# GpSimd's selections in place of VectorE's minima in the second causal pass, with newly searched orders

## The chip, the cores and the metric

The kernel runs on one core of one Trainium2 chip. The metric is the device time of one launch in microseconds (us), lower is better. The engines are TensorE (PE, matrix products; PEld is its weight load), VectorE (DVE), ScalarE (ACT), GpSimd (POOL) and SyncE (SP, which issues the DMAs here). Each engine runs its own list of instructions in order, and semaphores hold an instruction back until what it needs is there.

## The reference

Sixteen sequences of 250 tokens with 256 features go through five layers: a causal filter over tokens (250 become 251), attention with a mask, a feed-forward net with a quantised hidden layer, attention by distance, and a mixture of experts that routes to 8 experts. Each attention has 16 heads of 16 features. What the change touches is the mask of the first attention:

```
keep_col = cols % 4 != 3
mask = tril(ones(T, T)) * keep_col          # a token sees earlier ones, and no column 3, 7, 11, ...
att = q @ k.T / sqrt(16);  att = where(mask == 0, -inf, att);  y = softmax(att) @ v
```

## The kernel before, in words

A batch is one sequence. Its work is cut into stages with short names. The letter f stands for the masked attention, g for the attention by distance. `tok_s` and `tok_h` are the filter; `f_q`, `f_k`, `f_w` project queries, keys and values; `f_a0` to `f_a5` compute scores once, with the mask added, to find each row's maximum (VectorE reduces them); `f_m` turns the maxima into a row that a small DMA writes into the stacked queries `f.Q`; `f_b0` to `f_b7` compute the scores again, two heads a stage, keys on the partitions, now with the maximum subtracted. ScalarE takes their exponential into `fpr` (L730). The causal mask of this second pass is VectorE's work: a minimum with the tensor `causal`, which holds 0 where a key is later than the query and a huge number elsewhere (L1235). `f_v0` and `f_v1` multiply by the values (L850), eight heads each, `f_n0`, `f_n1`, `f_u`, `f_o` normalise and project, `f_t2`, `ff_a0` to `ff_a3` and `ff_b` are the feed-forward net.

In the second attention `g_s`, `g_y`, `g_t` normalise and transpose, `g_q`, `g_k`, `g_w` project, `g_p` on GpSimd (L620, L622) and `g_sqq` on ScalarE square keys and queries, and `g_sq` sums the squares. ScalarE and VectorE split these sums into a high part and a rest (`nh_`, L706, and `nl_`, L1200), and four small DMAs on SyncE write them into the stacked `g.Q` and `g.K` (L547, L548). `g_a0` to `g_a7` then find the nearest distance (VectorE's minima, L1223), `g_near` and `g_c0` to `g_c7` spread it, `g_b0` to `g_b7` compute distances again, ScalarE takes their logarithm (L747), half of it as an exponent (`g_d`, L750), VectorE shifts (L1245), and ScalarE takes the exponential (`g_e`, L753). `g_v`, `g_n`, `g_u`, `g_o`, `g_t2` follow, then the experts: `moe0`, `moe1`, `route`, `count`, `out`.

The table `PLAN` lists for every engine the stages of one turn in the order in which it runs them, each with a lag: in turn t the engine works on batch t minus lag. Turns 0 to 2 fill the pipeline, a loop on the chip runs turns 3 to 15 (13 turns with all stages), turns 16 to 18 empty it. The table `WARM` puts zero products (products of the zero tensor `spare`, 128 rows by 512 columns, that nobody reads) ahead of a stage of TensorE in one of the turns outside the loop; `BUSY` has three more such counts for turn 0, the last of them behind the first `f_k`.

Three things outside the tables set the order as well. The general results of TensorE take turns in three PSUM banks, the scores (`f_a`, `f_b`, `g_a`, `g_b`) in two double banks, `f_v` and `g_v` have one bank alone; a stage waits until what stood in its bank has been read. SyncE issues its DMAs in one queue. And a `g_v1` can only start when ScalarE has emptied the bank of the `f_v0` or `f_v1` before it.

Of the kernel before, what the change touches and what calls it, by code (L numbers as in the profile page):

```python
# [57 lines left out]
HUGE = 1e38  # L58
# [18 lines left out]
    "gpsimd": [("g_p", 3), ("g_r", 3), ("f_r", 1)],  # L77
# [3 lines left out]
               ("g_b6", 3), ("tok_s", 0), ("g_d6", 3), ("g_q", 2), ("g_sqq", 2), ("g_b7", 3), ("g_k", 2),  # L81
               ("g_e4", 3), ("g_d7", 3), ("f_b4", 1), ("g_e5", 3), ("g_e6", 3), ("f_b5", 1), ("g_sq", 2),
               ("g_e7", 3), ("f_v0", 1), ("tok_h", 0), ("f_b6", 1), ("f_b7", 1), ("g_v1", 3), ("f_t", 0),
               ("f_v1", 1), ("g_u", 3), ("g_b0", 2), ("f_q", 0), ("f_u", 1), ("g_o", 3), ("f_k", 0), ("g_b1", 2),
# [1283 lines left out]
```

## Time and profile before

| | |
|---|---|
| median of 3 runs | 1032.77 us (1031.97 to 1033.67) |
| the profiled execution | 1034.79 us, of which the profile's span is 1032.5 us |
| TensorE (PE) busy | 975.6 us, 94% of the span |
| VectorE (DVE) busy | 839.4 us, 81% |
| ScalarE (ACT) busy | 719.6 us, 70% |
| GpSimd (POOL) busy | 85.5 us, 8% |
| VectorE's minima in the second pass (L1235) | 88.3 us in 128 instructions |
| zero products out of `WARM` in banks (L869) | 44.5 us in 172 instructions |

Busy time is the sum of an engine's instructions. For TensorE it covers the time in which a product runs through the array, so neighbours overlap, and "busy" hides short gaps; the distance from one start to the next says more. The profiled execution was 2.0 us longer than the median, all in a span that the views below measure.

### The profile page before, as it was taken

Reading aid. Unit: us, or ns where it says so; the run is one execution under the profiler, and the core shown is the slowest. Engines: PE = TensorE matmul, PEld = TensorE weight load, DVE = VectorE, ACT = ScalarE, POOL = GpSimd, SP = SyncE. Lnnn points to the kernel's source line nnn. Section 1 sums busy time; section 2 is a strip of 40 time slices with the busy share of each in tenths; the row PEclk is TensorE's granted clock in tenths of the full one; section 3 lists DMA queues with packets and bytes.
Section 4 is the critical chain, followed back from the end, with each engine's and each line's share of the span. In section 5 each row is a group of like instructions: output and inputs, shape, how many; then the busy total and the mean of one; then the engine's idle time right before and its main releaser. Section 6 shows DMA issues by size and latency. Waiting matters only on the chain.

```text
span 1032.5 us, 24481 instructions
## 1 busy us (share of the span) xinstructions
PE 975.6 (94%) x8391; PEld 758.4 (73%) x8391; DVE 839.4 (81%) x1844; ACT 719.6 (70%) x1249; POOL 85.5 (8%) x94
## 2 busy tenths in 40 slices
...
GB/s 89 192 52 9 64 6 44 41 32 50 32 36 45 32 30 44 28 32 51 32 46 36 31 41 42 20 37 45 32 50 32 31 50 32 12 33 11 33 11 10
DMA packets 45867, 40.68 MB, mean 39 GB/s; under 512 B 6642, under 2 KB 45580, under 8 KB 45836
## 3 DMA queue, kind: packets, MB, share of 16 engines
...
q8 instruction: 18, 0.29, 0.1%
...
## 4 chain that ended last, share of the span: by engine, by line
PE 46%; DVE 18%; issue 14%; ACT 14%; DMA 4%; SPq 3%; DVEq 0%; ACTq 0%
PE bank L1036 11%; PE bank L813 4%; PE pair L959 4%; PE bank L822 4%; PE bank L850 4%; ACT gpr L747 3%; DMA g_K<-nl_ 3%; DVE g_ext L1223 3%; PE bank L1013 2%; ACT gpr L753 2%; PE pair L947 2%; ACT fpr L730 2%; PE pair L998 2%; ACT gpr L750 2%; DVE gpr L1245 2%
## 5 line engine op out<-in xcount | busy, mean ns | idle before, releaser
L1245 DVE SCALAR_TENSOR_TENSOR gpr<-gpr,bank 128x1004 f32<-128x1004 f32 x128 | 150.4, 1195 | 49.5 <-PE bank L987 47.5
L747 ACT ACTIVATE gpr<-pair 128x1004 f32<-128x1004 f32 x128 | 128.5, 1004 | 73.8 <-PE pair L998 73.6
L1223 DVE TENSOR_REDUCE g_ext<-pair 128x4 f32<-128x1004 f32 x128 | 151.4, 1194 | 9.8 <-PE pair L959 9.7
L753 ACT ACTIVATE gpr<-gpr 128x1004 f32<-128x1004 f32 x128 | 128.6, 1031 | 3.0 <-DVE gpr L1245 3.0
L750 ACT ACTIVATE gpr<-gpr 128x1004 f32<-128x1004 f32 x128 | 130.5, 1031 | 0.1
L1036 PE MATMUL bank<-f_yt,w 128*128 128x251 f32 x512 | 121.4, 382 | 0.2 <-ACT f_yt L663 0.2
L730 ACT ACTIVATE fpr<-pair 96x760 f32<-96x760 f32 x128 | 98.7, 787 | 12.8 <-PE pair L981 12.8
L1036 PEld LDWEIGHTS bank<-f_yt,w 128*128 128x128 f32 x512 | 92.4, 190 | 9.2 <-ACT f_yt L663 0.7
L1235 DVE TENSOR_TENSOR fpr<-fpr,causal 96x508 f32<-96x508 f32 x128 | 88.3, 700 | 6.0 <-ACT fpr L730 6.0
L776 ACT ACTIVATE h<-bank,col 128x251 fp8e4<-128x251 f32 x128 | 53.4, 469 | 42.4 <-PE bank L1036 40.5
L998 PE MATMUL pair<-g_Q,g_K 128*128 128x251 f16 x512 | 76.3, 272 | 5.2 <-ACT gpr L747 3.9
L959 PE MATMUL pair<-g_K,g_Q 128*128 128x251 f16 x512 | 76.1, 272 | 4.7 <-DMA g_K<-nl_ 4.5
L850 PE MATMUL bank<-gpr,g_V 128*32 128x251 f32 (+1 forms) x1024 | 61.2, 377 | 7.2 <-ACT f_pv L737 5.9
L1215 DVE TENSOR_REDUCE f_ext<-pair 128x4 f32<-128x768 f32 x64 | 59.6, 952 | 9.3 <-PE pair L948 7.2
L998 PEld LDWEIGHTS pair<-g_Q,g_K 128*128 128x128 f16 x512 | 47.3, 98 | 25.7 <-ACT gpr L747 8.0
L959 PEld LDWEIGHTS pair<-g_K,g_Q 128*128 128x128 f16 x512 | 47.3, 98 | 18.9 <-issue 10.0
L615 POOL TENSOR_TENSOR g_hb<-g_h,row_go 128x512 f32<-128x512 f32 x16 | 20.8, 1300 | 482.7 <-DVE res L1318 482.7
L869 PE MATMUL bank<-spare 128*128 128x512 bf16 x172 | 44.5, 390 | 9.8 <-DVE gpr L1245 3.3
L987 PE MATMUL bank<-near,head_row 128*128 128x251 f16 x256 | 48.5, 273 | 4.8 <-ACT h L776 2.4
L850 PEld LDWEIGHTS bank<-gpr,g_V 128*32 128x32 f32 (+1 forms) x1024 | 31.0, 109 | 28.7 <-ACT f_pv L737 8.5
L981 PE MATMUL pair<-f_Q,f_K 128*96 128x254 f16 x256 | 52.0, 272 | 0.0
L737 ACT ACTIVATE f_pv<-bank 128x508 f32<-128x508 f32 x32 | 19.1, 596 | 46.5 <-PE bank L850 46.2
...
## 6 DMA issues: line engine op xcount, KB each, us to landing
f_Q<-f_qh SPq DMA_DIRECT2D x32, 128.0 KB, 3.4
f_K<-f_kh SPq DMA_DIRECT2D x32, 128.0 KB, 3.8
g_Q<-g_qh SPq DMA_DIRECT2D x32, 128.0 KB, 3.4
g_K<-g_kh SPq DMA_DIRECT2D x32, 128.0 KB, 3.8
xs<-in_x SPq DMA_DIRECT2D x16, 128.0 KB
f_Q<-f_ql SPq DMA_DIRECT2D x16, 128.0 KB, 4.3
f_K<-f_kl SPq DMA_DIRECT2D x16, 128.0 KB, 4.4
g_Q<-g_ql SPq DMA_DIRECT2D x16, 128.0 KB, 4.3
```

The lines of the kernel that those rows point to most:

```text
L730: ac.activation(fpr[:, slot:slot + 2, :], sco.bank(stage)[0:KEPT, :, 0:TS + TS1], ACT.Exp, scale=HD ** -0.5).then_inc(f_exp.sem, 1)
L747: ac.activation(slots, sco.bank(stage)[:, :, 0:2 * T], ACT.Ln).then_inc(g_log.sem, 1)
L750: ac.activation(slots, slots, ACT.Exp, scale=0.5).then_inc(g_dist.sem, 1)
L753: ac.activation(slots, slots, ACT.Exp, scale=-1.0).then_inc(sg.pr.sem, 1)
L850: mm = pe.matmul(*args, start=(m == 0), stop=(m == 1), tile_position=(0, 32 * c), skip_group_check=True)
L959: mm = pe.matmul(sco.bank(stage)[:, k, n * T:(n + 1) * T], g.Q[:, h, n * P:(n + 1) * P], g.K[:, h, 0:T], start=True, stop=True)
L998: mm = pe.matmul(sco.bank(stage)[:, n, k * T:(k + 1) * T], g.K[:, h, n * P:(n + 1) * P], g.Q[:, h, 0:T], start=True, stop=True)
L1036: mm = pe.matmul(gen.bank(stage)[:, n * TP:n * TP + T], w1[:, m, (2 * k + n) * P:(2 * k + n + 1) * P], f.yt2[:, m, 0:T], start=(m == 0), s ...
L1215: ve.tensor_reduce(f.ext[:, 1, h:h + 4].rearrange("p (j a) -> p j a", j=2), bank[:, :, 0:4 * KEPT].rearrange("p j (a c) -> p j a c", a=2), ...
L1223: ve.tensor_reduce(g.ext[:, :, 2 * n2:2 * n2 + 2].rearrange("p k j -> p j k"), sco.bank(stage)[:, :, 0:2 * T].rearrange("p h (k t) -> p h ...
L1235: ve.tensor_tensor(t, t, causal[:, None, :].to_broadcast([KEPT, 2, TS]), ALU.min).then_inc(sf.pr.sem, 1)
L1245: ve.scalar_tensor_tensor(t, t, CLOSEST, shift[:, None, 0:2 * T].to_broadcast([P, 2, 2 * T]), ALU.max, ALU.subtract).then_inc(g_shift.sem, 1)
```

## The change

1. The mask of the second pass moves from VectorE to GpSimd. VectorE's minima (L1235), the tensors `causal` and `mask_k` and the product that made them go. GpSimd has eight new stages, `f_x0` to `f_x7`, one behind each exponential: four selections (`affine_select`, which keeps an element where a linear function of its indices is not negative and writes 0 elsewhere), for each of two heads one over 2 blocks of 96 columns and one over 2 blocks of 32. `f_v` waits for `f_masked`, which these raise. The score tiles change their layout so that the diagonal blocks lie side by side, 382 columns in place of 380 for each head.
2. The order of the stages on all engines is new (`PLAN`), and so are the counts of zero products (`WARM`).
3. The first batch's input is issued by ScalarE's queue at the very start, and no longer by SyncE's between the filter's taps and its weights.
4. `BUSY[2]`, the zero products behind the first `f_k`, goes from 26 to 38.

The core of the diff, with one line for the tables:

```diff
-BUSY = (22, 15, 26)
+BUSY = (22, 15, 38)
...
-    "gpsimd": [("g_p", 3), ("g_r", 3), ("f_r", 1)],
+    "gpsimd": [("f_x3", 1), ("f_x4", 1), ("f_x5", 1), ("f_x6", 1), ("f_x7", 1), ("g_r", 2), ("f_r", 0),
+               ("f_x0", 0), ("f_x1", 0), ("f_x2", 0), ("g_p", 1)],
...
-    (18, "g_v1"): 24, (18, "g_n0"): 4, (18, "g_u"): 4, (18, "g_o"): 2, (18, "g_t2"): 15, (18, "moe0"): 2,
+    (18, "g_v1"): 22, (18, "g_n0"): 4, (18, "g_u"): 4, (18, "g_o"): 2, (18, "g_t2"): 15, (18, "moe0"): 2,
...
-                    sp.dma_start(xs[:, 0, :], x[bass.ds(i, 1), 0:P, :].rearrange("o p d -> (o p) d")).then_inc(x_in.sem, 16)
-                    sp.dma_start(xs[0:TIN - P, 1, :], x[bass.ds(i, 1), P:TIN, :].rearrange("o p d -> (o p) d")).then_inc(x_in.sem, 16)
                     if first(b):
                         load_filter()
                         load_others()
+                    else:
+                        sp.dma_start(xs[:, 0, :], ...
...
+                if stage.startswith("f_x"):
+                    n2 = int(stage[3:])
+                    slot = 2 * n2 % NPF
+                    po.wait_ge(sf.pr.sem, sf.pr.at(b, n2 + 1))
+                    settled(po)
+                    for h in range(2):
+                        blocks = fpr[:, slot + h, 0:2 * P].rearrange("p (n t) -> p n t", n=2)
+                        for base, step_, t in ((0, 1, blocks[:, :, 0:KEPT]), (2, 3, blocks[:, :, KEPT:P])):
+                            ins = po.affine_select(out=t, in_=t, compare_op=ALU.is_ge, fill=0.0, base=base,
+                                                   pattern=[[0, 2], [step_, t.shape[2]]], channel_multiplier=-1)
+                    ins.then_inc(f_masked.sem, 1)
...
         def _(ac):
+            ac.dma_start(xs[:, 0, :], x[0:1, 0:P, :].rearrange("o p d -> (o p) d")).then_inc(x_in.sem, 16)
+            ac.dma_start(xs[0:TIN - P, 1, :], x[0:1, P:TIN, :].rearrange("o p d -> (o p) d")).then_inc(x_in.sem, 16)
...
-                        pe.matmul(o[:, 0:TS1], f.K[:, h, P:P + KEPT], f.Q[:, h, P:TS], start=True, stop=True)
-                        mm = pe.matmul(o[:, TS1:TS1 + TS], f.K[:, h, 0:KEPT], f.Q[:, h, 0:TS], start=True, stop=True)
+                        pe.matmul(o[:, P:TW], f.K[:, h, 0:KEPT], f.Q[:, h, 0:TS], start=True, stop=True)
+                        mm = pe.matmul(o[:, 0:P], f.K[:, h, P:P + KEPT], f.Q[:, h, P:TP], start=True, stop=True)
...
-                    pe.wait_ge(sig.pr.sem, sig.pr.at(b, 4 * n4 + 4))
+                    if layer is f:
+                        pe.wait_ge(f_masked.sem, f_masked.at(b, 4 * n4 + 4))
+                    else:
+                        pe.wait_ge(sg.pr.sem, sg.pr.at(b, 4 * n4 + 4))
...
-                    t = fpr[:, 2 * n2 % NPF:2 * n2 % NPF + 2, 0:TS]
-                    ve.wait_ge(f_exp.sem, f_exp.at(b, n2 + 1))
-                    ve.tensor_tensor(t, t, causal[:, None, :].to_broadcast([KEPT, 2, TS]), ALU.min).then_inc(sf.pr.sem, 1)
```

Three places show how the new order moves work. The first is TensorE in the loop, from `g_sq` (the sums of squares, bank<-sq,heads_of) to the first `g_a` (pair<-g_K,g_Q). Before:

```order
L926 MATMUL bank<-sq,heads_of 32x125 x2
L813 MATMUL bank<-wg_v,g_yt 128x256 x4
...
L981 MATMUL pair<-f_Q,f_K 96x254
...
L850 MATMUL bank<-gpr,g_V 32x251 x16
...
L831 MATMUL bank<-ident,f_y 128x128 x4
...
L959 MATMUL pair<-g_K,g_Q 128x251 x4
```

And in the changed kernel, whose lines are numbered some ten higher:

```order
L933 MATMUL bank<-sq,heads_of 32x125 x2
...
L988 MATMUL pair<-f_Q,f_K 96x128
...
L859 MATMUL bank<-fpr,f_V 32x254 x4
L859 MATMUL bank<-fpr,f_V 32x126 x4
...
L859 MATMUL bank<-gpr,g_V 32x251 x16
...
L966 MATMUL pair<-g_K,g_Q 128x251 x4
...
L840 MATMUL bank<-ident,f_y 128x128 x4
```

The projection `g_w` (bank<-wg_v,g_yt) and the transposition `f_t` (bank<-ident,f_y) stood between the two and stand behind the first `g_a` now; `f_v0` (bank<-fpr,f_V) has come in between. `g_w` itself is now far down, behind `g_t2`.

The second place is ScalarE between the high part of the keys (`g_kh`) and the high part of the sums (`nh_`). Before:

```order
L645 ACTIVATE g_kh<-bank,colk 128x251 x2
L753 ACTIVATE gpr<-gpr 128x1004
L750 ACTIVATE gpr<-gpr 128x1004
...
L730 ACTIVATE fpr<-pair 96x760
L753 ACTIVATE gpr<-gpr 128x1004 x2
...
L730 ACTIVATE fpr<-pair 96x760
L706 ACTIVATE nh_<-bank,nscale 64x126
```

And now:

```order
L654 ACTIVATE g_kh<-bank,colk 128x251 x2
L762 ACTIVATE gpr<-gpr 128x1004
...
L739 ACTIVATE fpr<-pair 96x764
L759 ACTIVATE gpr<-gpr 128x1004
L762 ACTIVATE gpr<-gpr 128x1004
...
L739 ACTIVATE fpr<-pair 96x764
...
L739 ACTIVATE fpr<-pair 96x764
L715 ACTIVATE nh_<-bank,nscale 64x126
```

One exponential of the second attention (`g_e`, L753 before) has moved behind `nh_`, and one of the first attention (L730 before) has come ahead of it.

The third place is TensorE in turn 1, at the first `f_m` (bank<-ident,f_ext), which follows the last `f_a` (mask_q). Before:

```order
L948 MATMUL pair<-mask_q,sorted_ident 128x96
L869 MATMUL bank<-spare 128x512 x4
L970 MATMUL bank<-ident,f_ext 16x128 x2
L869 MATMUL pair<-spare 128x512 x10
L980 MATMUL pair<-f_Q,f_K 96x126
```

And now:

```order
L955 MATMUL pair<-mask_q,sorted_ident 128x96
L889 MATMUL bank<-toep,xs 128x160
L892 MATMUL bank<-toep,xs 128x123
L889 MATMUL bank<-toep,xs 128x160
L892 MATMUL bank<-toep,xs 128x123
L977 MATMUL bank<-ident,f_ext 16x128 x2
L878 MATMUL pair<-spare 128x512 x10
```

The filter of batch 1 (`tok_s`, bank<-toep,xs) stands ahead of `f_m` now; before it came after six stages of `f_b` and `f_w`.

## Rows read from the trace of the kernel before

**Rows 1.** Two stretches of one turn: length, busy PE, PEld, DVE, ACT, POOL.

```profile
374.48:397.08 22.60, 21.72 (x217) 16.50 (x217) 18.75 (x42) 22.12 (x37) 3.47 (x3) 1.00 0.21 36
397.08:431.95 34.87, 34.35 (x290) 28.87 (x290) 32.55 (x73) 22.57 (x43) 1.27 (x1) 1.00 0.18 38
```

**Rows 2.** The first stretch again, VectorE's minima (L1235) alone.

```profile
374.48:397.08 22.60, 5.38 (x8) 1.00 0.21 36
```

**Rows 3.** TensorE in time (start, length, instruction, idle before) in that turn.

```profile
371.15 0.38 PE L970 MATMUL bank<-ident,f_ext 128*16 128x128 f32 x2
...
371.84 0.39 PE L987 MATMUL bank<-near,head_row 128*128 128x251 f16 x2
...
391.17 1.99 PE L813 MATMUL bank<-wg_v,g_yt 128*128 128x256 f32 x8
393.00 0.22 PE L980 MATMUL pair<-f_Q,f_K 128*96 128x126 f16 x1
...
397.08 0.60 PE L959 MATMUL pair<-g_K,g_Q 128*128 128x251 f16 x4 [0.32 <-DMA g_K<-nl_]
...
412.01 0.60 PE L831 MATMUL bank<-ident,g_y 128*128 128x128 f32 x4
412.45 0.59 PE L959 MATMUL pair<-g_K,g_Q 128*128 128x251 f16 x4
413.27 0.60 PE L998 MATMUL pair<-g_Q,g_K 128*128 128x251 f16 x4 [0.23 <-ACT gpr L747]
413.83 1.15 PE L1053 MATMUL bank<-weg,g_yt 128*128 128x264 f32 x4
415.08 0.60 PE L998 MATMUL pair<-g_Q,g_K 128*128 128x251 f16 x4
...
415.95 1.06 PE L1053 MATMUL bank<-weg,g_yt 128*128 128x264 f32 x4
416.85 0.60 PE L831 MATMUL bank<-ident,f_y 128*128 128x128 f32 x4
```

**Rows 4.** ScalarE in time, the first stretch.

```profile
377.47 0.28 ACT L635 ACTIVATE g_inverse<-g_mean_var,epsc 128x2 f32<-128x2 f32 x1
...
387.77 1.04 ACT L750 ACTIVATE gpr<-gpr 128x1004 f32<-128x1004 f32 x1
388.70 0.79 ACT L730 ACTIVATE fpr<-pair 96x760 f32<-96x760 f32 x1
389.38 1.96 ACT L753 ACTIVATE gpr<-gpr 128x1004 f32<-128x1004 f32 x2
...
391.93 0.75 ACT L706 ACTIVATE nh_<-bank,nscale 64x126 f16<-64x126 f32 x2
```

**Rows 5.** GpSimd in time: selections of the setup, and an addition in the loop.

```profile
4.66 0.29 POOL L580 TENSOR_SCALAR_AFFINE_SELECT ident<-ident 128x128 f32<-128x128 f32 x1 [0.23 <-POOL mask_k L576]
...
5.60 0.56 POOL L583 TENSOR_SCALAR_AFFINE_SELECT mask_q<-mask_q 128x96 bf16<-128x96 bf16 x1
...
376.25 1.27 POOL L611 TENSOR_TENSOR f_hb<-f_h,row_fo 128x512 f32<-128x512 f32 x1 [9.42 <-DVE g_h L1279]
```

**Rows 6.** VectorE in time, the minimum that starts beside that addition.

```profile
377.21 0.85 DVE L1235 TENSOR_TENSOR fpr<-fpr,causal 96x508 f32<-96x508 f32 x1
```

**Rows 7.** TensorE in time, turn 0 behind the first `f_k`.

```profile
27.04 5.78 PE L788 MATMUL bank<-spare 128*128 128x512 bf16 x26
...
35.73 0.24 PE L941 MATMUL pair<-f_K,f_Q 96*128 96x96 f16 x1 [2.86 <-DMA f_K<-f_kl]
```

**Rows 8.** The stretch of the first `f_a`: behind POOL's busy time the granted clock.

```profile
35.70:42.20 6.50, 6.22 (x58) 5.30 (x59) 3.83 (x5) 0.00 (x0) 0.00 (x0) 0.50 1.03 356
```

**Rows 9.** SyncE's queue in time: the second batch's input.

```profile
33.67 0.53 SPq L505 DMA_DIRECT2D xs<-in_x  x1
```

**Rows 10.** DMA issues from 30 to 45 us: size and us to landing.

```profile
row_b<-in_b_b SPq DMA_DIRECT2D x1, 128.0 KB, 9.6
```

**Rows 11.** TensorE in time, the first `g_c2` of turn 18.

```profile
991.42 3.17 PE L869 MATMUL bank<-spare 128*128 128x512 bf16 x7 [1.76 <-DVE gpr L1245]
```

More of the change, by code:

```diff
@@ L53 @@
 TOKEN_HALVES = ((0, 126), (126, T))
+TW = TS + P
 ROWM = 3 * HD
@@ L57 @@
 NEG = -1e30
-HUGE = 1e38
 PLAN = {
@@ L76 @@
              ("f_q", 0), ("f_k", 0), ("f_ql", 0), ("f_kl", 0), ("out", 3)],
-    "gpsimd": [("g_p", 3), ("g_r", 3), ("f_r", 1)],
[3 rows of a table removed]
[L81 to L84, printed above, removed]
[14 rows of a table removed]
-               ("g_d3", 3), ("ff_b", 2), ("g_s", 2), ("f_b0", 1), ("f_w", 1), ("g_y", 2), ("f_b1", 1),
[6 rows of a table removed]
[8 rows of a table added]
+               ("g_u", 3), ("g_o", 3), ("f_q", 0), ("f_u", 1), ("f_k", 0), ("g_b1", 2), ("g_d0", 2), ("g_d1", 2),
[15 rows of a table added]
+               ("g_d5", 3), ("g_d6", 3), ("g_q", 2), ("g_k", 2), ("tok_h", 0), ("f_w", 1), ("g_d7", 3),
[3 rows of a table added]
+               ("moe1", 3), ("g_m", 2), ("route", 3), ("count", 3)],
 }
 WARM = {
[8 rows of a table removed]
[7 rows of a table added]
     (18, "count"): 6}
@@ L298, in build @@
         NPF, NPG = 12, 12
-        fpr = sb("fpr", [KEPT, NPF, TS + TS1])
+        fpr = sb("fpr", [KEPT, NPF, TW])
         gpr = sb("gpr", [P, NPG, 2 * T])
@@ L361, in build @@
         f_h2b = signal("f_out16", 1)
+        f_masked = signal("f_masked", NH // 2)
         g_stack = signal("g_stack", 10, 16)
@@ L388, in build @@
         sco.readers = {
-            **{f"f_a{n}": (f_ext, n + 1) for n in range(6)}, **{f"f_b{n}": (f_exp, n + 1) for n in range(8)},
+            **{f"f_a{n}": (f_ext, n + 1) for n in range(6)}, **{f"f_b{n}": (sf.pr, n + 1) for n in range(8)},
             **{f"g_a{n}": (g_ext, n + 1) for n in range(8)}, **{f"g_b{n}": (g_log, n + 1) for n in range(8)}}
         val.readers = {f"{h}_v{n}": (s.pv, n + 1) for h, s in (("f", sf), ("g", sg)) for n in range(2)}
-        SMALL = 26
+        SMALL = 23
         settles = sem("settles")
@@ L575, in _ @@
             step(po.memset(ones[:], 1.0))
-            step(po.memset(mask_k[:], HUGE))
             settle()
@@ L584, in _ @@
                                   pattern=[[-4, P // 4], [-1, 3]], channel_multiplier=1))
-            for t, base, pattern in ((mask_k[:, 0:KEPT], 0, [[4, P // 4], [1, 3]]), (mask_k[:, KEPT:P], 3, [[4, P // 4]])):
-                step(po.affine_select(out=t, in_=t, compare_op=ALU.is_ge, fill=0.0, base=base,
-                                      pattern=pattern, channel_multiplier=-1))
             step(po.affine_select(out=tri[:], in_=tri[:], compare_op=ALU.is_ge, fill=0.0, base=0,
@@ L729, in _ @@
                     await_result(ac, stage, b)
-                    ac.activation(fpr[:, slot:slot + 2, :], sco.bank(stage)[0:KEPT, :, 0:TS + TS1], ACT.Exp, scale=HD ** -0.5).then_inc(f_exp.sem, 1)
+                    ac.activation(fpr[:, slot:slot + 2, :], sco.bank(stage)[0:KEPT, :, 0:TW], ACT.Exp, scale=HD ** -0.5).then_inc(sf.pr.sem, 1)
                 if stage[0:3] in ("f_v", "g_v"):
@@ L910, in _ @@
                     keep_busy(busy_after)
-                    if stage == "f_k" and first(b):
-                        pe.matmul(banks[3][0:KEPT, 0:P], sorted_ident[:, 0:KEPT], mask_k[:, :], start=True, stop=True).then_inc(pre_pe, 1)
                 if stage in ("f_w", "g_w"):
```

15 lines of the change are left out of this document (4 added, 11 removed), and 60 rows, old and new, of tables (PLAN, WARM).

## Prediction

> **What bounds the kernel now.** Thirteen of the nineteen turns run in the loop, so I read one turn first: the table of windows, split where engines change places, then the timelines of TensorE and ScalarE inside it, then the two ends of the program. The windows [rows 1] cut a turn of 57.47 us at two points: TensorE's first `f_b`, right behind `ff_b` (374.48), and the first `g_a` (397.08). In the first stretch of 22.60 us ScalarE is busy for 22.12, in the second of 34.87 VectorE for 32.55 and TensorE for 34.35. So the stretches have different owners, and VectorE's 81% of the page is a mean over both.
>
> What owns the first stretch is a chain. `ff_b` ends, VectorE adds and takes statistics, and ScalarE starts `g_s` at 377.47, 2.99 us into it. From there ScalarE works through its list until `nh_` is done at 391.93 + 0.75 = 392.68 [rows 4]: 15.21 us with hardly a gap. The rest of `nh_`, four DMAs in SyncE's queue and their landing take 4.40 us, and TensorE's `g_a0` waits for them: its row names the DMA g_K<-nl_ [rows 3]. TensorE waits little by this row (0.32 us) because it had other products to do meanwhile, `g_w` and `f_t` among them.
>
> In the second stretch TensorE nearly fills the time; three rows show what it waits for. From 412.45 to 413.27 a `g_a` of four products takes 0.82 us, where four transpositions took 0.44; the next row names ScalarE's logarithm (L747). `moe0` takes 415.08 - 413.83 = 1.25 us with the `g_b` behind it held back, `moe1` 416.85 - 415.95 = 0.90 [rows 3]. That is 0.38 + 0.35 = 0.73 us of waits.
>
> **VectorE's minima go.** They are 5.38 us a turn, and all eight lie in the first stretch [rows 2], where ScalarE is the owner. On ScalarE's chain they stand nowhere: `g_s` waits for the statistics, and no minimum stands ahead of those. So removing them is worth nothing by itself, and I cost it at 0; it would be worth something if VectorE were late for `nl_` or the rest of the keys, which rows 4 give no room for, since ScalarE has no gaps in which it would wait for VectorE.
>
> **ScalarE's order.** Between `g_s` and `nh_` the new list has the same work but for four instructions: one `g_d` and one `g_e` fewer, two exponentials of `f_b` more. A step of the first kind lasts 388.70 - 387.77 = 0.93 us, one of the second 389.38 - 388.70 = 0.68 [rows 4]. The chain becomes 2 x 0.68 - 2 x 0.93 = 0.50 us shorter. What hides nothing: `nh_` still stands behind all of it, and the 2.99 and 4.40 us at both ends stay.
>
> **TensorE's order.** The new list takes `g_w` (393.00 - 391.17 = 1.83 us) and `f_t` (0.44, as the four transpositions at 412.01) out of the first stretch and puts them into the second, and takes `f_m` and `g_b5` (371.84 - 371.15 = 0.69 us together) the other way [rows 3]. In the first stretch TensorE's time was filler under ScalarE's chain; `f_v0` comes forward inside the same stretch, and the filler that leaves becomes waiting ahead of `g_a0`. In the second stretch, which TensorE nearly fills, 1.83 + 0.44 - 0.69 = 1.58 us are added. Against that, the new order puts `g_w` and `moe0` between the `g_b` that stood close together, so I let both waits of 0.73 us go. It also makes two: `f_t` now stands right behind `g_a0` and needs ScalarE's `tok_h`, which comes behind an exponential, and VectorE's `count` follows `route` with nothing between. No row shows them; from 0 to 0.3 us a turn, and I take 0.1, near the small gaps that are left in rows 3. The turn: 57.47 - 0.50 + 1.58 - 0.73 + 0.10 = 57.92, 0.45 us more; in 13 turns +5.8 us.
>
> **GpSimd's selections.** Each pair of heads has four, of 192 and 64 elements a partition, 128 on average. The setup shows 0.29 us for 128 elements in one run and 0.56 us for 96 in runs of three [rows 5]. The new patterns run on unbroken, so I take 0.29, or 1.2 us a pair and 9.3 us a turn on an engine that was idle for 52 of 57 us; the dear end is 0.75 each, 3 us a pair, 24 us a turn. TensorE's `f_v0` waits for the fourth pair now, and behind it in TensorE's queue stand `f_b7`, `g_v1` and `g_a0`. In GpSimd's own list `g_p`, which `g_sq` needs, stands behind the third pair, whose exponential ScalarE has done before it starts on `g_q`. `g_v1` also waits for ScalarE to do `nh_`, two `g_e` (0.75 and 1.96 us, rows 4) and to empty `f_v0`'s bank. Under that, some 0.9 us of lateness of `f_v0` is hidden by my estimate, so 1.2 us a pair costs 0, and pairs of over 2 us start to cost. The two columns more in each score tile are 1% of `f_b` and cost nothing that shows.
>
> **The start.** TensorE waits 2.86 us for a DMA behind the 26 zero products, which run at 0.22 us each [rows 7], and the stretch that follows has a granted clock of 0.50, which is 1.2 of 2.4 GHz [rows 8]. Twelve more products fill 2.6 us of the wait, so the clock should stay at its upper level, and the 6.5 us of `f_a` shrink; to no less than what VectorE's maxima need, so by 2 us, 3.2 at most. The input's move takes two issues of some 0.4 us (the row of a later one has 0.53 [rows 9]) off SyncE's queue ahead of the weights: up to 0.7 us. But `tok_s` of batch 1 now stands ahead of the first `f_m`. Its input is issued at 33.67 [rows 9] behind the feed-forward weights, and 128 KB issued just before it took 9.6 us [rows 10]: it lands at 43.3 or later, or 42.6 with the queue 0.7 us ahead, after `f_a` ends even now. TensorE idles there, and may fall to the lower clock again. What comes back is that `tok_s` is then out of the way of `f_b`. I take -1 us for the whole start, between -3 and +2.
>
> **The end.** In turn 18 seven zero products stand ahead of `g_c2` and take 3.17 us at the lower clock, after a wait of 1.76 us [rows 11]. Now there are five, 0.42 us each: -0.85 us; and by the new rotation of banks `g_c2` waits for VectorE's first shift and not the second, up to 1.1 us earlier. I take -1.4, between 0 and -2.5.
>
> **The sum.** +5.8 - 1.0 - 1.4 = +3.4 us: 1038.2 us against the profiled execution's 1034.79 (a span of 1032.5 and 2.3 around it), and 1036 against the median of 1032.77, which is 2.0 under the profiled one.
>
> **Rivals.** *The second stretch closes up* (0.30). VectorE's list was searched anew with less to do, and TensorE's 0.52 us of idle time in the second stretch [rows 1] might go beyond what I allow, with no new wait. Then the turn is 57.82 - 0.52 = 57.30, -2.2 us in 13 turns, and with both ends 1028; 1025 if the ends give their best. For it: VectorE is 93% busy there and any slack helps. Against: none of the minima was there [rows 2], and 1.58 us of TensorE's work come in. It decides if TensorE's second stretch stays under 35.6 us.
>
> *It balances* (0.18): about 0.2 us a turn, taken back by the ends; 1031 to 1035.
>
> *The selections are late* (0.10). At 3 us a pair `f_v0` comes 1.8 us later, of which 0.9 are hidden: 0.9 us on `g_a0`, 12 us in 13 turns, 1048. It decides from 2 us a pair. For it speaks the row of 0.56 us, against it that its pattern is broken into threes. A minimum that started beside GpSimd's addition took 0.85 us [rows 6], where the mean of the eight is 0.67 [rows 2], so the two engines do meet: the addition ended at 377.52 [rows 5]. The Trainium skill (SBUF — State Buffer, on the two separate sides of SBUF) has it that VectorE and GpSimd share a port pair as an exclusive lock, and that an operation of VectorE with two SBUF inputs and a GpSimd operation that reads SBUF block each other wholly. By that rule the minimum would have waited 0.31 us and selections would wait for VectorE's two-input operations as well; the trace shows 0.18. With the minima gone few such operations are left in the first stretch, so I leave the chance small.
>
> *The zero products don't hold the clock*: the start gives 2 us less, 1038; part of the forecast's own range.
>
> **How the numbers follow.** The forecast has 0.42, its own range 1034.9 to 1046, the upper end being no wait gone (0.73 x 13 = 9.5 us). This kernel's runs can't tell less than 0.2%, about 2.1 us, from nothing. Slower by more: 0.42 + 0.10 = 0.52; within: 0.18; faster: 0.30. The range from 1026 to 1046 leaves out the best of the first rival and the late selections.
>
> **What would show it.** Right: the loop's turn at 57.6 to 58.3 us; TensorE idle for about 2 us ahead of `g_a0`, put down to the DMA g_K<-nl_; the second stretch (first `g_a` to next `ff_b`'s end) near 36 us; VectorE 5 us less busy and only in the first stretch; pairs of selections near 1.2 us; a clock of 1.0 in the first `f_a`, and then a wait for xs. Wrong: a turn under 57.3 us, or selections that `f_v0` waits for by more than a few tenths.

## The result, and the profile after

The changed kernel takes 1037.03 us (median of 12 runs, 1035.01 to 1039.02); the kernel before took 1033.47 in the same session (12 runs, 1031.36 to 1036.85). The ratio is 1.0031 with a 95% interval of 1.0020 to 1.0041, so the change costs 2.1 to 4.2 us. The profiled execution after lasted 1035.73 us with a span of 1034.0; before, 1034.79 and 1032.5.

The two stretches of one loop turn, cut as before at the end of `ff_b` and at the first `g_a` (columns as in [rows 1]):

```profile
374.17:396.34 22.17, 20.00 (x213) 15.02 (x210) 14.18 (x33) 21.74 (x36) 10.63 (x31) 1.00 0.22 37
396.34:431.83 35.49, 35.40 (x301) 30.34 (x298) 32.53 (x74) 23.06 (x43) 2.44 (x6) 1.00 0.18 37
```

Against [rows 1] the first stretch is 0.43 us shorter and VectorE 4.57 us less busy in it (18.75 to 14.18); the second is 0.6 us longer, and TensorE is busy in all but 0.09 us of it. The turn went from 57.48 to 57.63 us, a mean over the 13 loop turns. TensorE in time shows where its order changed (start, length, instruction, idle before):

```profile
394.50 1.91 PE L859 MATMUL bank<-gpr,g_V 128*32 128x251 f32 x32 [1.40 <-ACT f_pv L746]
396.34 0.60 PE L966 MATMUL pair<-g_K,g_Q 128*128 128x251 f16 x4
...
412.64 1.89 PE L822 MATMUL bank<-wg_v,g_yt 128*128 128x256 f32 x8
414.37 0.59 PE L1005 MATMUL pair<-g_Q,g_K 128*128 128x251 f16 x4
414.80 1.06 PE L1063 MATMUL bank<-weg,g_yt 128*128 128x264 f32 x4
415.69 0.59 PE L1005 MATMUL pair<-g_Q,g_K 128*128 128x251 f16 x4
...
416.99 1.13 PE L1063 MATMUL bank<-weg,g_yt 128*128 128x264 f32 x4
417.96 0.59 PE L1005 MATMUL pair<-g_Q,g_K 128*128 128x251 f16 x4
```

`g_w` (412.64) takes 1.73 us of the second stretch to the next start. `moe0` now takes 415.69 - 414.80 = 0.89 us instead of 1.25 [rows 3], so its wait is gone. The hole that `g_w` and `f_t` left lies ahead of `g_v1` (394.50), not ahead of `g_a0`. ScalarE in the same stretch, from the start of `g_s` on, shows what `g_v1` waited for:

```profile
377.43 0.30 ACT L644 ACTIVATE g_inverse<-g_mean_var,epsc 128x2 f32<-128x2 f32 x1
...
391.22 0.75 ACT L715 ACTIVATE nh_<-bank,nscale 64x126 f16<-64x126 f32 x2
391.87 1.96 ACT L762 ACTIVATE gpr<-gpr 128x1004 f32<-128x1004 f32 x2
393.85 0.59 ACT L746 ACTIVATE f_pv<-bank 128x508 f32<-128x508 f32 x1
```

`g_v1` needs the last two `g_e` (391.87) and the bank that `f_pv` empties, which stands behind them. VectorE's addition for `g_w` has moved too. In the second stretch it now stands in the middle of VectorE's list:

```profile
397.01 1.21 DVE L1233 TENSOR_REDUCE g_ext<-pair 128x4 f32<-128x1004 f32 x1
...
415.45 0.74 DVE L1158 TENSOR_SCALAR f_y<-f_hb,f_mean_var,f_inverse 128x256 f32<-128x256 f32 x2
416.10 0.75 DVE L1202 TENSOR_TENSOR g_V<-bank,row_gv 128x256 f32<-128x256 f32 x2
416.76 0.41 DVE L1283 TENSOR_TENSOR z<-bank,row_be 128x256 f32<-128x256 f32 x1
```

It holds the list for 416.76 - 416.10 = 0.66 us. GpSimd's selections in that turn:

```profile
380.67 3.21 POOL L611 TENSOR_SCALAR_AFFINE_SELECT fpr<-fpr 96x192 f32<-96x192 f32 x12 [3.10 <-ACT fpr L739]
387.39 1.16 POOL L627 TENSOR_TENSOR sq<-g_kh,g_kl 128x512 f32<-128x512 f16 x1 [3.51 <-DVE g_kl L1196]
388.63 1.04 POOL L629 TENSOR_TENSOR sq<-sq 128x512 f32<-128x512 f32 x1
389.62 3.21 POOL L611 TENSOR_SCALAR_AFFINE_SELECT fpr<-fpr 96x192 f32<-96x192 f32 x12
395.30 2.27 POOL L611 TENSOR_SCALAR_AFFINE_SELECT fpr<-fpr 96x192 f32<-96x192 f32 x8 [2.46 <-ACT fpr L739]
```

Three pairs take 3.21 us, 1.07 a pair (1.2 forecast). Outside the loop, three rows of TensorE: the start, turn 16, and the end.

```profile
34.34 0.20 PE L948 MATMUL pair<-f_K,f_Q 96*128 96x96 f16 x1 [0.35 <-DMA f_K<-f_kl]
...
43.43 0.90 PE L889 MATMUL bank<-toep,xs 128*128 128x160 f32 x2 [3.57 <-DMA xs<-in_x]
...
926.83 1.24 PE L878 MATMUL pair<-spare 128*128 128x512 bf16 x5 [2.38 <-DVE g_ext L1233]
...
994.27 1.25 PE L878 MATMUL bank<-spare 128*128 128x512 bf16 x5 [1.10 <-DVE gpr L1245]
```

The first `f_a` waits 0.35 us instead of 2.86 [rows 7]. The clock over it (us, TensorE busy, granted clock, DMA share, GB/s) held, and fell in the wait behind it:

```profile
34.00:36.00 2.00, 1.40 (x24) 1.00 1.08 346
36.00:38.00 2.00, 1.66 (x25) 1.00 1.10 380
43.00:46.00 3.00, 2.57 (x10) 0.50 0.00 1
```

Split at the ends of `ff_b`, the profiled executions of all kernels compare like this (us, worked out from TensorE's timelines and the spans; the rows below the second are the experiments; each ratio, as a 95% interval, is to the runs of before in its own session):

| kernel | to the first `ff_b` end | turn 2 | 13 loop turns (mean) | turn 16 | last `ff_b` to the end | median, ratio to before |
|---|---|---|---|---|---|---|
| before | 90.91 | 53.66 | 747.20 (57.48) | 55.02 | 85.70 | 1033.47 |
| after | 89.81 | 53.88 | 749.14 (57.63) | 56.81 | 84.37 | 1037.03, 1.0020 to 1.0041 |
| e_mask | 89.90 | 52.92 | 745.09 (57.31) | 54.60 | 84.19 | 1030.31, 0.9947 to 0.9976 |
| e_nomask | 90.92 | 52.76 | 745.27 (57.33) | 54.61 | 85.75 | 1029.63, 0.9941 to 0.9970 |
| e_mask_start | 91.14 | 53.14 | 746.89 (57.45) | 54.59 | 84.34 | 1029.06, 0.9939 to 0.9966 |
| e_oldstart | 89.43 | 54.19 | 749.64 (57.66) | 58.56 | 84.07 | 1035.73, 1.0012 to 1.0033 |
| e_gw | 89.31 | 53.88 | 757.45 (58.27) | 57.88 | 84.29 | 1046.34, 1.0107 to 1.0139 |
| e_gwv | 89.75 | 56.01 | 745.02 (57.31) | 57.30 | 83.23 | 1034.08, 0.9991 to 1.0010 |
| e_short | 89.80 | 53.89 | 741.52 (57.04) | 56.83 | 84.28 | 1027.93, 0.9931 to 0.9958 |
| e_twice | 96.25 | 56.80 | 770.17 (59.24) | 60.01 | 84.29 | 1070.64, 1.0342 to 1.0369 |
| e_tok | 89.55 | 53.88 | 750.53 (57.73) | 58.49 | 85.13 | 1039.93, 1.0044 to 1.0070 |
| e_tok2 | 87.80 | 55.00 | 773.37 (59.49) | 58.08 | 84.34 | 1064.70, 1.0281 to 1.0317 |
| e_w16 | 91.36 | 53.88 | 749.22 (57.63) | 55.52 | 86.02 | 1037.48, 1.0019 to 1.0042 |

Before to after the parts give -1.1, +0.2, +1.9, +1.8 and -1.3: +1.5 us of span. The ratio of the times says +3.2 (2.1 to 4.2). Three of the parts differ by over 1 us between executions whose code there is the same: the first part (after and e_w16), the last (after and e_w16, e_mask and e_nomask) and turn 16 (after and e_oldstart). They are compared at equal clocks further down. The loop's mean does not move by more than 0.03 us where its code is the same, but for e_mask_start, one of whose turns took 58.94 us and most of the others 57.3.

### The profile page after: what moved, and what is told of

Same layout as the page of the kernel before. It is cut to its first block, busy times and chain, and to the rows that moved or that the text cites. A ratio compares the mean times of both kernels' runs of the same rounds, so it can differ in the third digit from the quotient of the medians.

```text
span 1034.0 us, 24945 instructions
## 1 busy us (share of the span) xinstructions
PE 960.4 (93%) x8372; PEld 756.7 (73%) x8394; DVE 765.5 (74%) x1714; ACT 721.4 (70%) x1249; POOL 217.2 (21%) x603
## 4 chain that ended last, share of the span: by engine, by line
PE 59%; ACT 16%; DVE 12%; issue 8%; DMA 2%; SPq 1%; DVEq 0%; ACTq 0%
PE bank L1046 11%; PE bank L822 10%; PE bank L831 8%; PE pair L966 5%; ACT fpr L739 4%; PE bank L840 4%; ACT gpr L762 4%; PE pair L1005 3%; PE bank L859 3%; PE bank L1063 3%; PE bank L1023 2%; ACT gpr L759 2%; DVE gpr L1245 2%; PE pair L954 2%; PE bank L994 1%
## 5 line engine op out<-in xcount | busy, mean ns | idle before, releaser
L611 POOL TENSOR_SCALAR_AFFINE_SELECT fpr<-fpr 96x192 f32<-96x192 f32 (+1 forms) x512 | 133.5, 297 | 120.8 <-ACT fpr L739 116.3
L739 ACT ACTIVATE fpr<-pair 96x764 f32<-96x764 f32 x128 | 99.1, 805 | 8.3 <-PE pair L988 8.0
L618 POOL TENSOR_TENSOR f_hb<-f_h,row_fo 128x512 f32<-128x512 f32 x16 | 20.6, 1288 | 205.8 <-DVE g_h L1279 197.6
L1005 PEld LDWEIGHTS pair<-g_Q,g_K 128*128 128x128 f16 x512 | 49.9, 98 | 15.0 <-ACT gpr L756 0.6
L987 PE MATMUL pair<-f_Q,f_K 128*96 128x254 f16 x256 | 56.1, 280 | 4.8 <-ACT fpr L739 3.6
L644 ACT ACTIVATE g_inverse<-g_mean_var,epsc 128x2 f32<-128x2 f32 x32 | 9.5, 296 | 72.0 <-DVE g_mean_var L1143 70.4
L859 PE MATMUL bank<-fpr,f_V 96*32 96x254 f32 (+1 forms) x1024 | 47.8, 327 | 0.3 <-DVE f_V L1202 0.2
```

What stands on the lines that cost most here:

```text
L611: ins = po.affine_select(out=t, in_=t, compare_op=ALU.is_ge, fill=0.0, base=base, pattern=[[0, 2], [step_, t.shape[2]]], channel_multiplie ...
L739: ac.activation(fpr[:, slot:slot + 2, :], sco.bank(stage)[0:KEPT, :, 0:TW], ACT.Exp, scale=HD ** -0.5).then_inc(sf.pr.sem, 1)
L859: mm = pe.matmul(*args, start=(m == 0), stop=(m == 1), tile_position=(0, 32 * c), skip_group_check=True)
L1005: mm = pe.matmul(sco.bank(stage)[:, n, k * T:(k + 1) * T], g.K[:, h, n * P:(n + 1) * P], g.Q[:, h, 0:T], start=True, stop=True)
```

## The experiments

**e_mask: the masks' move alone**, in the orders of before.

```
-    ve.tensor_tensor(t, t, causal[:, None, :].to_broadcast([KEPT, 2, TS]), ALU.min).then_inc(sf.pr.sem, 1)
+    po.affine_select(out=t, in_=t, compare_op=ALU.is_ge, fill=0.0, base=base, ...)   # stages f_x0 to f_x7
     PLAN, WARM, BUSY and the first input: as before, without VectorE's f_b
```

> The kernel before with one thing of the change alone: GpSimd's selections in place of VectorE's minima, with the layout that they need; orders, zero products and the first input stay as before. Theory (the minima lay in a stretch that ScalarE's list and the DMAs hold, so taking them away is worth nothing): a loop turn of 57.4 to 57.6 us against 57.47, VectorE 5.4 us less busy a turn, time within 2 us of the kernel before (ratio 0.998 to 1.002). Rival 1 (VectorE's relief shortens the first stretch): turn 57.0 or less, 1027 us or less. Rival 2 (the selections come later than the minima did): turn 57.9 or more, 1040 us or more, with TensorE's f_v0 or f_v1 waiting for GpSimd.

Faster: 1030.31 us, a ratio of 0.9947 to 0.9976, and a loop turn of 57.31 us, between the theory and rival 1. One turn (the same columns as above):

```profile
372.21:394.65 22.44, 21.64 (x217) 16.55 (x217) 14.71 (x35) 21.95 (x37) 11.13 (x33) 1.00 0.21 37
394.65:429.51 34.86, 34.35 (x290) 28.86 (x291) 32.39 (x72) 22.62 (x43) 1.88 (x4) 1.00 0.18 38
```

The first stretch is 0.16 us shorter than in [rows 1], the second the same. Neither theory in full: the relief of VectorE is small in the loop, but not nothing.

**e_nomask: no mask at all**, to see whether the selections cost anything.

```
-    pe.wait_ge(f_masked.sem, f_masked.at(b, 4 * n4 + 4))     # e_mask without its stages f_x
+    pe.wait_ge(sf.pr.sem, sf.pr.at(b, 4 * n4 + 4))
```

> The kernel before with the causal mask of the second pass left out altogether: the layout that the selections need, but neither minima nor selections. Theory (the selections are hidden in full, and what the masks' move is worth is all VectorE's relief): loop turn 57.25 to 57.32 us against 57.30 with the selections, time 1029 to 1031.5 us. Rival (the selections still cost something, as waits of f_v0 or f_v1): turn 57.2 or less, 1028 us or less.

1029.63 us; the loop turn is 57.31 to 57.33 us in both. So the selections are hidden in full, and the rival is out. Its start and its end happen to be those of before to within 0.05 us, which leaves VectorE's relief by itself: -0.9 us in turn 2, -1.9 in the loop, -0.4 in turn 16, together -3.2.

**e_twice: every selection twice.**

```
+    for again in range(2):
         ... the four selections of a pair ...
         ins.then_inc(f_masked.sem, 1)
+        if again == 0: po.wait_ge(f_masked.sem, f_masked.at(b, 2 * n2 + 1))
```

> The kernel after with every selection done twice on the same values, the second set of four behind the first by a signal of GpSimd: some 2.2 us a pair instead of 1.06. Theory (one set is hidden, with under a microsecond to spare for f_v0 and more for f_v1; from about 2 us a pair the last pairs are late): f_v0 still within 0.7 us of its place, f_v1 waits 1.0 to 1.5 us for the last pair, turn 58.1 to 59.1 against 57.62, time 1044 to 1060 us. Rival 1 (GpSimd's work lies far from the path): turn 57.6 to 57.7, time within 2 us of after. Rival 2 (the selections hold VectorE up by sharing its way to the memory): VectorE's instructions of the first stretch longer by over 10%, and a loss of over 2 us a turn, 1068 us or more.

1070.64 us and a loop turn of 59.24, both dearer than expected. Of the 33.5 us that the span grew over after, 21.0 lie in the loop; the rest is in the turns outside it (6.4 ahead of the first `ff_b` end) and was not followed. TensorE's waits over eight turns (line, released by, us in total, times, longest), and one turn:

```profile
PE bank L863 <- POOL fpr L612: 17.8, 16, 1.4
```

```profile
390.04:412.21 22.17, 20.06 (x213) 15.04 (x210) 14.19 (x32) 21.75 (x36) 15.85 (x52) 1.00 0.22 37
412.21:449.29 37.08, 35.45 (x301) 30.36 (x298) 32.63 (x74) 23.08 (x43) 5.50 (x17) 1.00 0.17 35
```

The place was as expected: `f_v0` and `f_v1` wait for GpSimd, 17.8 us in 16 waits, the longest 1.4; the first stretch keeps its 22.17 us, since `f_v0`'s lateness is covered, and the second grows by 1.6, since nothing covers `f_v1`'s. VectorE's busy time in the first stretch is 14.19 us against 14.18 in after, with GpSimd busy for 15.85 against 10.63, so rival 2 is out, although the time lies where it put it. The rule of the Trainium skill that the prediction weighed (SBUF — State Buffer, on the two separate sides of SBUF) names, among others, VectorE's operations with two SBUF inputs. The minima were such; with them gone few are left that meet the selections, so these rows agree with the rule but hardly test it.

**e_gw: `g_w` back into the hole of the first stretch.**

```
 tensor: ("f_b7", 1), +("g_w", 2), ("g_v1", 3), ("g_a0", 2), ...  ("g_t2", 3), -("g_w", 2), ("g_b2", 2)
 vector: ("g_a0", 2), +("g_w", 2), ("g_n0", 3), ...               ("f_z", 1), -("g_w", 2), ("moe0", 3)
```

> The kernel after with the second layer's value projection g_w moved out of the second stretch of the turn to just ahead of g_v1, where TensorE waits 1.40 us for ScalarE (VectorE's part of it goes right behind the first g_a). Theory (the second stretch is TensorE's own, 35.46 us without a wait, and g_w's 1.73 us there is what the change added; in the first stretch it lies in the wait): first stretch 22.17 to at most 22.6 us, second 33.7 to 34.9, turn 56.3 to 57.2 against 57.62, turn 16 shorter by up to 1.8 us, time 1018 to 1031 us. Rival (VectorE holds the second stretch with 32.5 us of work, or the other rotation of the banks brings new waits): turn 57.5 or more, time within 2 us of after.

Slower, 1046.34 us; the theory fell. One turn, and what TensorE waits for over eight turns:

```profile
376.42:398.91 22.49, 21.72 (x220) 16.45 (x218) 14.50 (x34) 21.74 (x36) 10.89 (x32) 1.00 0.22 37
398.91:434.67 35.76, 34.20 (x293) 28.76 (x290) 32.34 (x73) 23.02 (x43) 2.16 (x5) 1.00 0.18 36
```

```profile
PE bank L1023 <- DVE g_V L1202: 6.0, 8, 0.7
PE bank L1063 <- ACT g_yt L672: 4.7, 8, 0.6
```

TensorE has 1.2 us less to do in the second stretch, and the stretch is 0.3 us longer. TensorE now waits where it never waited in after: 0.75 us a turn for VectorE to empty `g_w`'s bank, and 0.6 for ScalarE's `g_yt` ahead of `moe0`. The latter follows VectorE's second `g_y` (that of the experts), which starts 12.66 us after the first `g_a` instead of 12.03, with the 0.66 us of `g_V` ahead of it. So what was taken off one engine came back as waits for two others. The edit is not a clean test of TensorE's part: the addition stands behind the first `g_a` in VectorE's list, and `g_w`'s bank stays taken until it is done.

**e_gwv: `g_w` off both engines' second stretch.** VectorE adds into a staging tile in its idle time ahead of `f_y`, in the first stretch, and GpSimd copies it.

```
-    ve.tensor_tensor(layer.V[:, k, :, 0:HD], bank, bv, ALU.add)              # behind g_v1's eviction
+    ve.tensor_tensor(vstage[:], bank, row["gv"], ALU.add).then_inc(g_staged.sem, 1)
+    po.tensor_copy(g.V[:, :, :, 0:HD], vstage[...]).then_inc(sg.v.sem, 1)    # behind f_x7
```

> The kernel after with g_w ahead of g_v1 on TensorE, as in the run that moved g_w alone, and VectorE's addition for it (0.66 us) no longer in the second stretch: VectorE adds into a staging tile in its 3.2 us of idle time ahead of f_y, and GpSimd copies that tile to its place after its last selections. Theory (formed from the run that moved g_w alone: the second stretch is held from two sides, by TensorE's 35.46 us without a wait and by VectorE's list, about 34.2 us from the first g_a reduction on, with 0.66 us more where g_V's addition stands in it; taking g_w off TensorE alone therefore gains nothing): second stretch 34.6 to 35.1 us against 35.75 there and 35.46 in after, first stretch 22.3 to 22.6, turn 57.0 to 57.6, time 1026 to 1037 us. Rival 1 (the other rotation of the banks holds the second stretch): second stretch 35.5 or more, turn 57.9 or more. Rival 2 (TensorE's order alone is the bound, and VectorE has room): second stretch 34.0 or less.

```profile
374.98:397.48 22.50, 21.72 (x220) 16.46 (x217) 15.18 (x35) 21.77 (x36) 10.93 (x32) 1.00 0.22 37
397.48:432.29 34.81, 34.00 (x292) 28.77 (x289) 31.67 (x71) 23.02 (x43) 2.77 (x6) 1.00 0.19 37
```

The second stretch is 34.81 us, inside the 34.6 to 35.1 of the theory; rival 1 wanted 35.5 or more, rival 2 34.0 or less. One wait of e_gw stays and the other is gone (eight turns):

```profile
PE bank L1071 <- ACT g_yt L680: 4.8, 8, 0.6
```

So of the 0.95 us by which this stretch is shorter than that of e_gw, 0.75 are the wait for `g_w`'s bank, which the earlier addition empties sooner. How much VectorE's shorter list gives by itself, and how much the bank, is not told apart. The turn is 57.31. The time, 1034.08, is no better than that of before, since turns 2 and 16 are 2 us longer than there.

**e_short: ScalarE's list made shorter.** Two of its exponentials do a quarter of their columns; the rest is left out.

```
+    some = slots[:, :, 0:T // 2] if n2 in (4, 5) else slots
-    ac.activation(slots, slots, ACT.Exp, scale=-1.0)
+    ac.activation(some, some, ACT.Exp, scale=-1.0)
```

> The kernel after with two of ScalarE's exponentials of the first stretch, g_e4 and g_e5, cut to a quarter of their columns (2 x 125 instead of 2 x 502; the rest of these two pairs is left without its exponential). Theory (ScalarE's list with the transfers behind it sets the first stretch, and TensorE's 1.40 us wait ahead of g_v1 is a wait for it): ScalarE 1.2 to 1.3 us less busy in the first stretch, first stretch 20.9 to 21.6 us against 22.17, second stretch 35.46 as before, turn 56.3 to 57.1, time 1020 to 1030 us. Rival (TensorE's or VectorE's own order holds the first stretch nearly as long): first stretch 21.9 to 22.2, time within 3 us of after's 1037.

```profile
372.10:393.92 21.82, 20.07 (x212) 15.06 (x210) 14.37 (x34) 20.65 (x37) 10.86 (x32) 1.00 0.22 38
```

The turn (57.04) and the time (1027.93 us) lie where the theory had them, but not by its way: ScalarE is 1.09 us less busy and the first stretch only 0.35 shorter, and 0.3 us of the turn's gain lie in the second, which the theory left as it was. ScalarE's own timeline there shows where the rest went:

```profile
385.21 0.80 ACT L739 ACTIVATE fpr<-pair 96x764 f32<-96x764 f32 x1 [0.64 <-PE pair L989]
```

The exponential of `f_b3` now waits 0.64 us for TensorE, which had run `tok_h` first. So this stretch, too, is held from two sides: ScalarE's list, and TensorE's order 0.35 us behind it. For the first stretch the result lies between theory and rival.

**e_mask_start and e_oldstart: the start's three edits**, put into e_mask, and taken out of after.

```
-BUSY = (22, 15, 26)                                       e_oldstart: the other way round
+BUSY = (22, 15, 38)
+ac.dma_start(xs[:, 0, :], x[0:1, 0:P, :] ...)             # in place of SyncE's two
```

> The kernel before with the masks on GpSimd, as run already, and the start of the change: 38 zero products instead of 26 ahead of the first f_a, and the first input on ScalarE's queue; the orders stay as before. Theory (the start's items hold the clock in the first f_a and bring the loads forward): first f_a at clock 1.0, first ff_b end 87.5 to 89.0 us against 89.9, loop turn 57.3 as without them, time 1027.5 to 1029.5 us against 1030.3. Rival (what the first f_a gain is waited for again, by the loads or by the next step): first ff_b end 89.5 to 90.2, time within 1 us of 1030.3.

1029.06 us against e_mask's 1030.31; the intervals overlap, so this pair can't be told apart. The first `ff_b` ends at 91.14 us, later than theory and rival had it. In this profile everything up to the zero products came late: they began at 28.47 us, in e_mask's at 25.71, with a granted clock of 0.51 from 11 to 16 us against 1.00. Counted from the zero products the first `ff_b` ends after 62.67 us, against 64.19 in e_mask, 63.87 in before and 63.60 in e_nomask. So in the orders of before, where no `tok_s` stands ahead of `f_m`, the edits gain 0.9 to 1.5 us by the traces, and the clock ahead of them hid it.

> The kernel after with the start of before: 26 zero products ahead of the first f_a and the first input on the sync queue; the orders of after stay. Theory (in after's orders the second input is waited for ahead of f_b0, so that what the start's items gain in the first f_a is mostly waited out): first ff_b end 89.5 to 90.6 us against 89.81, loop turn 57.62 as in after, time 1036.5 to 1038 us against 1037.0. Rival (the items are worth the 2.7 us that their own rows gave): first ff_b end 92 us or more, time 1039 us or more.

1035.73 us against after's 1037.03, again overlapping, and the first `ff_b` ends at 89.43, just below the theory's range, where it ended at 89.81 with the edits. The rows say why nothing is lost. Without the twelve products the clock falls, as forecast:

```profile
36.00:38.00 2.00, 1.65 (x16) 0.67 1.11 381
38.00:40.00 2.00, 1.91 (x21) 0.50 1.00 390
```

but `tok_s` starts when its input lands:

```profile
43.47 0.90 PE L886 MATMUL bank<-toep,xs 128*128 128x160 f32 x2 [2.76 <-DMA xs<-in_x]
```

43.47 here, 43.43 in after. A faster `f_a` makes that wait 3.57 us instead of 2.76, and that is all it does. This run shows one thing more. Turn 16, whose code is that of after, took 58.56 us instead of 56.81, since the clock fell there:

```profile
927.11 2.35 PE L875 MATMUL pair<-spare 128*128 128x512 bf16 x6 [2.15 <-DVE g_ext L1230]
```

From 925 to 930 us the granted clock is 0.75 here and 1.00 in after.

**e_tok and e_tok2: that wait off the first batch's path.**

```
 tensor, e_tok:   ("f_m", 1), ("tok_s", 0), ("g_v0", 3), ...           # f_m ahead of tok_s
 tensor, e_tok2:  ("f_m", 1), ("g_v0", 3), ... ("g_c6", 3), ("tok_s", 0), ("g_q", 2)
 scalar, e_tok2:  ... ("f_b2", 1), ("tok_s", 0), ("g_d6", 3)
```

> The kernel after with TensorE's f_m ahead of tok_s instead of behind it, so that f_m of the first batch no longer stands behind the 3.57 us wait for the second input. Theory (that wait is on the start's path): f_m from 45.5 us to 41 to 42 us, f_b0 of the first batch from 49.0 to 45 to 47 us, first ff_b end from 89.8 to 86.5 to 88 us, loop turn unchanged at 57.6, time 1033.5 to 1035 us. Rival (another load or signal holds the first batch, or tok_s is then late for its own readers): first ff_b end within 0.5 us of 89.8, time within 1 us of after.

1039.93 us, as neither had it. The edit was badly chosen: `f_m` came forward to 40.86, but `tok_s` still stood ahead of `f_b0` with its wait, and the first `ff_b` ended only 0.26 us earlier. The loop turn became 0.10 us longer, not followed further, and turn 16 took 58.49 us, with the same six products at 2.12 us.

> The kernel after with tok_s behind f_m, f_b0 to f_b2, g_t and g_c6 on TensorE and behind f_b2 on ScalarE, instead of ahead of f_m; with f_m alone moved ahead of it, tok_s still stood ahead of f_b0 with its wait for the second input and the zero products behind it ran at 1.2 GHz. Theory (that wait and the low clock behind it cost the first batch some 4 us): f_b0 of the first batch at 44 to 45.5 us instead of 49.0, first ff_b end 86 to 88 us against 89.81, loop turn 57.5 to 57.8, time 1032 to 1036 us. Rival (the first batch is held by another chain further on): first ff_b end 89 us or more, time 1036 us or more.

The start did as expected: first `ff_b` end 87.80, 2.0 us earlier. The loop did not: 59.49 us a turn, and a time of 1064.70. Three of TensorE's waits in one turn:

```profile
PE bank L859 <- ACT f_pv L746: 1.4, 1, 1.4
PE bank L831 <- DVE gpr L1245: 0.8, 1, 0.8
PE pair L987 <- DMA f_Q<-nm: 0.4, 1, 0.4
```

Besides the old wait of `g_v1`, `g_q` waits 0.8 us for VectorE to be done with the bank of `g_c5` (in after it takes that of `g_t`: one more user stands ahead of it in the rotation), and `f_b0` 0.4 us for its row. That is not all of the 1.9 us; the rest was not followed. One order serves all turns, so what helps the first batch is paid 13 times.

**e_w16: turn 16 without its six zero products ahead of `g_a5`.**

```
-    (16, "g_a5"): 6,
```

> The kernel after without the six zero products ahead of g_a5 in turn 16, the first turn behind the loop, where TensorE waits 2.38 us for VectorE, then issues them, and VectorE waits 0.77 us for g_a5. Theory (they stand on the path there; turn 16 took 56.81 us against 55.02 before, and those six are 1.3 us): turn 16 of 55.3 to 55.9 us, all other turns as in after, time 1035.5 to 1036.5 us. Rival 1 (without them the clock falls behind the wait): turn 16 of 57.5 us or more, 1037.5 us or more. Rival 2 (VectorE's place of g_V is what makes turn 16 longer): turn 16 of 56.6 to 57.0.

Turn 16 took 55.52 us, 1.29 less, as the theory had it. The granted clock stayed at 1.00 behind the wait, so rival 1 is out in this execution. The time did not show the gain (1037.48 us): in the profiled execution the start and the end were 1.55 and 1.65 us longer with the same code. So the 1.3 us are shown by the trace and not by the measured time.

## Why the prediction was right, and where not

The forecast was +3.4 us; the medians lie 3.6 apart, and the ratio says 3.2 (2.1 to 4.2). The direction and the size came out, but step by step it is a sum of errors that cancel, so the size is luck. The loop was forecast at +5.8 and gave +1.9, the ends at -2.4 and gave nothing at equal clocks, and turn 16, which the sum does not have, cost 1.8 or more.

*The minima, costed at 0: too low.* e_nomask gives -3.2 us in its trace and e_mask 2.5 to 5.5 us in time. The reading behind the 0 was right for the loop's second stretch and nearly right for the first (0.16 us). It looked at the loop alone: turn 2 gave 0.9 and turn 16 0.4 us.

*ScalarE's order, -0.50 us a turn: right in sum, 0.43.* Of this 0.16 is VectorE's relief, and 0.27 the order (22.44 to 22.17). From `g_s` to the end of `nh_` the list takes 391.97 - 377.43 = 14.54 us instead of 15.21, so it gained 0.67; but `g_s` starts 3.26 us into the stretch instead of 2.99, a part that the prediction took to stay. The idea behind it, that ScalarE is the owner, fails beyond 0.35 us (e_short).

*TensorE's order, +0.95 us in the second stretch: mis-sized.* It measured +0.59 (57.63 - 22.17 = 35.46 us against 57.47 - 22.60 = 34.87). The work that came in is 1.73 + 0.44 - 0.69 = 1.48 us, 0.10 under the forecast. The waits fell by 1.48 - 0.59 = 0.89 us, where the forecast let 0.73 go and made 0.10. TensorE is idle for 0.09 us there, where it was 0.52. That is what the first rival named, and by its own sign, a second stretch under 35.6 us, it was right about this stretch (35.46); the turn, 57.63, lies about halfway between its 57.30 and the forecast's 57.92. What neither priced is VectorE's part of `g_w`. Where this addition stood, it cost next to nothing, as VectorE's rows of e_mask show:

```profile
394.51 0.76 DVE L1201 TENSOR_TENSOR g_V<-bank,row_gv 128x256 f32<-128x256 f32 x2 [0.84 <-ACT g_pv L745]
395.29 1.20 DVE L1232 TENSOR_REDUCE g_ext<-pair 128x4 f32<-128x1004 f32 x1
```

The first `g_a` is issued at 394.65 there and takes 0.60, so its reduction could not have started before 395.25. In after the addition is 0.66 us in the middle of a list that [rows 1] showed as 93% busy. TensorE hardly waits in after, so whether the addition holds it up there is not shown. What is shown is that the two belong together: e_gw took only TensorE's part away and lost; e_gwv took both and got 34.81, the 34.86 of e_mask. The turn's +0.45 was +0.15 (the two stretches and no more), so the term of +5.8 us was +1.9.

*The wait ahead of `g_a0`.* About 2 us were forecast there, put down to the DMA. It is 1.40 us, one stage earlier, ahead of `g_v1`, and it waits for ScalarE's `f_pv` behind two `g_e`. The prediction had named these as the cover for late selections and did not see that they come out last.

*The selections: right.* 1.07 us a pair, cost 0 (e_nomask). The point at which they start to cost, put at 2 us a pair by way of `f_v0`, is better placed at `f_v1`: at 2.1 us a pair it is `f_v1` that TensorE waits for, uncovered.

*The start, -1: the number came out (-1.1), not the reason.* The clock stayed up in `f_a`, as said, and the wait for xs came, as said, and it swallowed the whole gain (43.43 and 43.47). The -1.1 us arose ahead of all this. The same eight products in before, in after and in e_w16, which starts as after does:

```profile
11.50 3.68 PE L799 MATMUL pair<-sq 128*128 128x256 f32 x8 [0.98 <-DMA row_bo<-in_b_bo]
```

```profile
11.78 1.99 PE L808 MATMUL pair<-sq 128*128 128x256 f32 x8 [1.28 <-DMA row_bo<-in_b_bo]
```

```profile
11.66 3.43 PE L808 MATMUL pair<-sq 128*128 128x256 f32 x8 [1.17 <-DMA row_bo<-in_b_bo]
```

From 11 to 16 us the granted clock is 0.66, 1.00 and 0.66, and e_mask, which starts as before does, has 1.00. Counted from the zero products behind `f_k` (27.04 and 25.63), the first `ff_b` ends after 63.9 us in before and 64.2 in after. So in the orders of after the start gained nothing, and its number was luck.

*The end, -1.4: -1.3, by luck too.* There are fewer products and an earlier bank, as said: the wait is 1.10 instead of 1.76 us. But most of the 3.17 us in [rows 11] was the low clock (0.50 from 992 to 994 us). The same seven products behind the same wait, in e_mask and then in e_nomask:

```profile
987.12 1.68 PE L877 MATMUL bank<-spare 128*128 128x512 bf16 x7 [1.76 <-DVE gpr L1244]
```

```profile
988.17 3.03 PE L877 MATMUL bank<-spare 128*128 128x512 bf16 x7 [1.76 <-DVE gpr L1244]
```

The profiled execution of before was one that lost this. With the clock up, the end takes 84.2 to 84.3 us in the orders of before (e_mask, e_mask_start) and 84.4 in after; where it fell, 85.7 (before, e_nomask) and 86.0 (e_w16). So at equal clocks the change gains nothing at the end.

*Not foreseen: turn 16, +1.8 us.* The sum had no term for it. This turn has no `f_q` and `f_k`. TensorE waits 2.38 us for VectorE there, and then issues six zero products (the row above has five of them). Before had three in this place, behind a shorter wait:

```profile
925.23 0.82 PE L869 MATMUL pair<-spare 128*128 128x512 bf16 x3 [0.84 <-DVE g_ext L1223]
```

Without the six the turn is 1.29 us shorter (e_w16). That TensorE runs ahead of VectorE for want of `f_q` and `f_k` was not tested. The 1.8 us are those of an execution in which the clock stayed up; where it fell, the same turn cost 3.5 (e_oldstart, e_tok).

With both ends at nothing, +0.2, +1.9 and +1.8 are left: 3.9 us, within the 2.1 to 4.2 of the times.

Against e_mask the change's orders cost 0.32 us a turn, 4.1 in the loop, 2.2 in turn 16 and 1.0 in turn 2. The masks' move alone is the version that beats both: 1030.31 us, or 1029.06 with the start's edits, not told apart.
